# Which experts' gate-up rows are kept as bfloat16 for the second expert pass, and the order of that pass

### What does this kernel compute?

```python
x = x + 0.5 * ffn(layernorm(x))       # pass (inv) 0
x = x + causal_attention(layernorm(x))  # one head of 128
x = x + 0.5 * ffn(layernorm(x))       # pass (inv) 1, the same weights

def ffn(tokens):                      # T = 2048, H = 1024, I = 512
    topk_idx, topk_w = route(tokens)  # 4 of 32 experts
    h = silu(tokens @ gate_w[e].T) * (tokens @ up_w[e].T)   # per expert e
    mixed = sum over the 4 picks of topk_w * (h @ down_w[e].T)
    return mixed + shared_expert(tokens)                    # width 1024
```

### Which lines change?

The bfloat16 copy `gcache` now holds experts 29, 30 and 31. It is written in pass one by SyncE's queue from the buffers that hold these experts, one store each, issued once the buffer's load has landed and behind all of the pass's down rows. GpSimd waits for a store before the indirect load of that expert's second slot. In pass two the experts are taken in reverse, so that these three are the first; the eight casting copies of expert 16 between the passes are gone, and expert 16 is loaded from f32 in both passes.

```diff
--- before.py
+++ after.py
@@ -35,7 +35,8 @@
 GN = [len(range(b, NG, NL)) for b in range(NL)]
 VIRT = 128
 EARLY = 22
-CGU = (16,)
+CGU = (29, 30, 31)
+EXPERT = (range(NG), range(NG - 1, -1, -1))
 XB = 5
 MX = 5
 NX = 7
@@ -48,7 +49,7 @@
     "s_x0", "s_x1", "s_x2", "s_x3", "s_x4", "s_x5", "s_x6", "s_x7", "s_bias", "s_w", "s_rw", "s_pool", "s_pe", "s_dve", "dv",
     "ln_mv", "ln_m", "ln_q", "ln_rs", "ln_sc", "ln_x", "ln_tr", "ln_cp",
     "rt_mm", "rt_sg", "rt_sel", "rt_rk", "rt_ab", "rt_r", "rt_row",
-    "w_gu0", "w_gu1", "w_dn0", "w_dn1", "w_cv", "w_cg",
+    "w_gu0", "w_gu1", "w_dn0", "w_dn1", "w_cv", "w_wb0", "w_wb1", "w_wb2",
     "sh_g", "sh_u", "sh_act", "sh_mul", "sh_d", "sh_acc",
     "xs_a", "xs_b",
     "sp_x0", "sp_x1", "sp_x2", "sp_x3", "sp_x4", "sp_tr", "sp_xt",
@@ -1203,7 +1204,7 @@
 
     def pool_sp_x(g, inv, k, bound):
         b = k % XB
-        j = 3 * ORDER[k][0] + ORDER[k][1]
+        j = 3 * EXPERT[inv][ORDER[k][0]] + ORDER[k][1]
         if k >= XB:
             g.wait_ge(S["sp_tr"], NSCHED * inv + k - XB + 1)
         g.indirect_dma_start(
@@ -1218,24 +1219,14 @@
                             in_=wall[128 * e:128 * (e + 1), 8192 + 1024 * c:
                                      8192 + 1024 * (c + 1)]).then_inc(S["w_cv"], 16)
 
-    def pool_convert_gu(g, lo, hi):
-        for n in range(lo, hi):
-            e = CGU[n]
-            for c in range(8):
-                g.dma_start(out=gcache[128 * n:128 * (n + 1), 1024 * c:1024 * (c + 1)],
-                            in_=wall[128 * e:128 * (e + 1), 1024 * c:
-                                     1024 * (c + 1)]).then_inc(S["w_cg"], 16)
-
-    def pool_sp_gu(g, inv, e):
+    def pool_sp_gu(g, inv, p):
+        e = EXPERT[inv][p]
+        src = wall[128 * e:128 * (e + 1), 0:8192]
         if inv == 1 and e in CGU:
             n = CGU.index(e)
-            if n == 0:
-                g.wait_ge(S["w_cg"], 128 * len(CGU))
-            g.dma_start(out=wL[e % NL][:, 0:8192],
-                        in_=gcache[128 * n:128 * (n + 1), :]).then_inc(S[f"sp_wg{e % NL}"], 16)
-            return
-        g.dma_start(out=wL[e % NL][:, 0:8192],
-                    in_=wall[128 * e:128 * (e + 1), 0:8192]).then_inc(S[f"sp_wg{e % NL}"], 16)
+            g.wait_ge(S[f"w_wb{n}"], 16)
+            src = gcache[128 * n:128 * (n + 1), :]
+        g.dma_start(out=wL[p % NL][:, 0:8192], in_=src).then_inc(S[f"sp_wg{p % NL}"], 16)
 
     def pool_sp_dn(g, inv, e):
         if inv == 0 and e < EARLY:
@@ -1243,8 +1234,10 @@
                         in_=wall[128 * e:128 * (e + 1), 8192:12288]).then_inc(
                             S[f"sp_wd{e % NL}"], 16)
 
-    def pool_sp_over(g, e, i, bound):
-        j = 3 * e + i
+    def pool_sp_over(g, inv, e, i, bound):
+        j = 3 * EXPERT[inv][e] + i
+        if inv == 0 and i == 1 and e in CGU:
+            g.wait_ge(S[f"w_wb{CGU.index(e)}"], 16)
         g.indirect_dma_start(
             out=wL[e % NL], out_offset=None, in_=wall,
             in_offset=IndirectOffsetOnAxis(idxwi[:, j:j + 1], 0),
@@ -1288,7 +1281,7 @@
                 e, i = ORDER[m - 1]
                 if i < 2:
                     g.wait_ge(S["sp_d"], 2 * J)
-                    pool_sp_over(g, e, i + 1, bound)
+                    pool_sp_over(g, inv, e, i + 1, bound)
                 elif e + NL < NG:
                     g.wait_ge(S["sp_d"], 2 * J)
                     pool_sp_dn(g, inv, e + NL)
@@ -1309,7 +1302,6 @@
             for a in range(2):
                 pool_shared_w(g, a, 8192, 12288, "dn")
             pool_convert(g, 0, EARLY)
-            pool_convert_gu(g, 0, 1)
 
     def pool_program(g):
         pool_setup(g)
@@ -1368,8 +1360,14 @@
             else:
                 sy.wait_ge(S["sp_d"], 2 * (NSCHED * inv + ORDER.index((e - NL, 2)) + 1))
             sy.dma_start(out=wL[e % NL][:, 8192:12288],
-                         in_=wcache[128 * e:128 * (e + 1), :]).then_inc(
+                         in_=wcache[128 * EXPERT[inv][e]:128 * (EXPERT[inv][e] + 1), :]).then_inc(
                              S[f"sp_wc{e % NL}"], 16)
+
+    def sp_write_back(sy):
+        for n, e in enumerate(CGU):
+            sy.wait_ge(S[f"sp_wg{e % NL}"], 16 * (e // NL + 1))
+            sy.dma_start(out=gcache[128 * n:128 * (n + 1), :],
+                         in_=wL[e % NL][:, 0:8192]).then_inc(S[f"w_wb{n}"], 16)
 
     def sp_merge(sy, inv):
         sy.wait_ge(S["xs_a"], 96 * (inv + 1))
@@ -1402,6 +1400,8 @@
             sp_ln(sy, 2 * inv)
             sp_spill(sy, inv)
             sp_down_rows(sy, inv)
+            if inv == 0:
+                sp_write_back(sy)
             sp_merge(sy, inv)
         sy.wait_ge(S["y_st"], 16 * TT)
 
```

### Where does the old version spend its time?

How to read it: one execution, slowest core, us unless ns; L and a number is a source line. 1 busy time by engine, 2 the same in 40 slices (tenths; PEclk the granted TensorE clock), 3 DMA queues, 4 the chain that set the end, 5 groups by cost and what they waited for, 6 DMA issues and landing times.

```text
span 2298.4 us, 30132 instructions; the slowest of 8 cores (2252.6 to 2298.4 us)
## 1 busy us (share of the span) xinstructions
PE 1717.5 (75%) x9739; PEld 852.2 (37%) x9739; DVE 866.9 (38%) x1497; ACT 565.5 (25%) x910; POOL 654.4 (28%) x772
## 2 busy tenths in 40 slices
PE   3999787778778998932475899888888988889400
PEld 3444343334334444411222444344444444444200
DVE  5575222212222222228567666222222222222256
ACT  6111122212221222216735400022222222222100
POOL 3000233333333443310350000144443444343100
PEclk9999989888998999975686799999999999999755
DMA  9999999999999899759799999989999999998398
GB/s 243 146 136 146 163 190 190 188 189 193 192 196 192 221 213 231 224 134 326 221 126 126 136 130 143 210 171 235 230 226 244 205 229 213 225 234 232 132 307 326
DMA packets 134182, 460.40 MB, mean 200 GB/s; under 512 B 46212, under 2 KB 46340, under 8 KB 116626
## 3 DMA queue, kind: packets, MB, share of 16 engines
q0 software_dynamic: 97968, 307.48, 73.6%
q1 hardware_dynamic: 33890, 142.62, 20.0%
q10 hardware_dynamic: 2176, 8.39, 1.2%
HBM read 1393.69 MB, written 160.43 MB: 676 GB/s over the span
## 4 chain that ended last, share of the span: by engine, by line
PE 44%; DMA 42%; DVE 7%; issue 4%; ACT 1%; ACTq 0%; SPq 0%; DVEq 0%; POOL 0%; POOLq 0%
DMA wT<-wall,idxwi 20%; PE pa L405 10%; PE pa L416 8%; PE pb L385 8%; DMA wT<-pout_d 8%; DMA x_sb<-wall,idxwi 5%; DMA xfm<-wall,idxwi 5%; PE pa L301 4%; PE pa L313 4%; PE pb L331 4%; DVE x_sb L988 2%; PE pb L355 2%; DMA x_sb<-x 1%; DMA xfm<-wall 1%; PE pb L364 1%
## 5 line engine op out<-in xcount | busy, mean ns | idle before, releaser
L957 DVE COPY hfm<-pb 128x512 bf16<-128x512 bf16 x192 | 81.5, 425 | 842.2 <-PE pb L364 811.8
L405 PE MATMUL pa<-wT,xgT 128*128 128x512 bf16 x912 | 246.4, 419 | 122.2 <-DMA wT<-wall,idxwi 120.1
L1123 ACT ACTIVATE sG<-pa 128x512 bf16<-128x512 f32 x192 | 114.6, 597 | 551.0 <-PE pa L405 543.2
L416 PE MATMUL pa<-wT,xgT 128*128 128x512 bf16 x912 | 219.2, 384 | 0.0
L385 PE MATMUL pb<-wT,hfm 128*128 128x512 bf16 x912 | 215.4, 379 | 0.0
L972 DVE TENSOR_TENSOR sG<-pa,sG 128x512 bf16<-128x512 f32 x192 | 132.8, 692 | 217.9 <-PE pa L416 210.0
L988 DVE SCALAR_TENSOR_TENSOR x_sb<-wT,w4a,x_sb 128x1024 f32<-128x1024 f32 x128 | 164.4, 1284 | 99.0 <-DMA wT<-pout_d 88.5
L405 PEld LDWEIGHTS pa<-wT,xgT 128*128 128x128 bf16 x912 | 92.5, 104 | 255.2 <-issue 169.7
L1209 POOL DMA_INDIRECT xln<-xln_d,rowi x78 | 80.3, 1030 | 249.0 <-issue 126.7
L1113 ACT COPY spool<-pb 128x512 f32<-128x512 f32 x156 | 91.3, 586 | 231.4 <-PE pb L385 231.4
L405 PE MATMUL pa<-xfm,xgT 128*128 128x512 bf16 x336 | 96.6, 439 | 68.9 <-DMA xfm<-wall,idxwi 61.5
(11 more groups left out here) (235 smaller groups left out, 2360.9 us busy)
## 6 DMA issues: line engine op xcount, KB each, us to landing
wT<-wall POOLq DMA_DIRECT2D x38, 2048.0 KB
wT<-pout_d SPq DMA_DIRECT2D x22, 2048.0 KB, 16.4
wcache<-wall POOLq DMA_DIRECT2D x128, 256.0 KB, 121.3
xfm<-wall POOLq DMA_DIRECT2D x13, 2048.0 KB
wT<-wcache SPq DMA_DIRECT2D x25, 1024.0 KB
x_sb<-wall POOLq DMA_DIRECT2D x12, 2048.0 KB
wT<-pout_d SPq DMA_DIRECT2D x20, 1024.0 KB, 14.1
wT<-wall POOLq DMA_DIRECT2D x13, 1024.0 KB
```

Of the source, the lines that this page charges most:

```text
L405: i_ = te.matmul(pGU[k % 2][:, 0:512], xT[:, 128 * kk:128 * (kk + 1)], wL[b][:, 512 * kk:512 * (kk + 1)], start=(kk == 0), stop=(kk == KC ...
L416: i_ = te.matmul(pGU[2 + k % 2][:, 0:512], xT[:, 128 * kk:128 * (kk + 1)], wL[b][:, 4096 + 512 * kk:4096 + 512 * (kk + 1)], start=(kk == 0 ...
L1123: s.activation(out=sG[:, 512 * q:512 * (q + 1)], in_=pGU[q][:, 0:512], func=AF.Silu).then_inc(S["sp_act"], 1)
```

### What were the times without the change?

| what | value |
|---|---|
| median of 3 runs | 2306.99 us (2302.19 to 2376.61) |
| the profiled execution | 2299.97 us |
| its span, slowest core | 2298.4 us (cores 2252.6 to 2298.4) |
| TensorE busy | 1717.5 us, 75% |
| VectorE, ScalarE, GpSimd busy | 38%, 25%, 28% |
| software queue (GpSimd), bytes and share of 16 engines | 307.48 MB, 73.6% |
| hardware queue (SyncE) | 142.62 MB, 20.0% |
| chain that ended last, by engine | PE 44%, DMA 42%, DVE 7% |

### What was expected?

The prediction took the DMA engines to be the limit in both expert passes, with TensorE closely behind. Its terms, 4 - 8 + 6 = +2 us from a fast 2302 to 2307 us, gave 2306 us, range 2288 to 2326 us.

### Faster or slower?

New time over old: 1.0097, so slower.

| | before | after |
|---|---|---|
| median | 2303.35 us (6 runs) | 2324.62 us (6 runs, 2320.93 to 2326.31) |
| ratio to before | | 1.0097, 95% interval 1.0081 to 1.0113 |
| span, slowest core | 2298.4 us | 2323.7 us |
| span, mean of the cores | 2280.6 us | 2310.3 us |

The change makes the kernel 21 us slower, 0.97%, clear of noise. In some executions the cores of one die show a lower granted clock and the time is some per cent longer, so the ratios and traces here leave such executions out, while the medians hold them. A note on the kernel: in pass one the down rows of experts 0 to 21 are cast on their way in as well, and only those of experts 22 to 31 come from the bfloat16 copy.

A forecast was written before the change was run, and what follows sets the result against it.

The forecast's parts named there:

- The tail: End of pass one: three stores, about 20 us of DMA time, mostly fit into 32 us of idle DMA time; 4 us added.
- The wait of several slots' lead: Tail of pass one: stores' landings are waited for several slots ahead of the buffer's next use, but GpSimd stands still meanwhile.
- The one rival that the prediction named: Tail of pass one: store waits line up with last casting loads, about 45 us added, 2352 us; slower by over 2%: 0.04.
- The start of pass two: First loads of pass two without casts: TensorE's 7.4 us wait for the second expert's rows goes; 8 us removed.
- the rest of the saved DMA time: Start of pass two: fourth and fifth loads still start from TensorE's progress, so DMA time saved beyond the wait ends as idleness.
- The middle of pass two: Expert 16 in pass two: losing its cast-free load, where two experts took 36.4 us, costs 6 us.

### Why the prediction failed at the tail of pass one

The prediction was 2306 us, a sum of +4 us at the tail of pass one, -8 us at the start of pass two and +6 us in its middle. Measured were 2324.6 us against 2303.4 us, ratio 1.0097 (1.0081 to 1.0113). The time lies just inside the stated range of 2288 to 2326 us, but a change of 21 us isn't the one of 2 us that was forecast.

**The tail, forecast +4 us, measured +20.0 us (73.7 to 93.7 us, mean of eight cores): the failed step, and the main cause of the slowdown.** The kernel writes three experts' gate-up rows from their buffers to HBM at the tail of pass one, 6.3 MB in three stores on SyncE's queue, and GpSimd waits for each before the next indirect load into its buffer. The prediction counted 32 us of idle DMA time from 940 to 1000 us in the trace before and put the 20 us of stores there. The idle time was there and the order was wrong. The stores left at 935 to 947 us on the slowest core, beside the last casting load and the indirect loads of the next slots; the idle time came later. In the trace after, the share is 1.01 from 940 to 960 us while TensorE works 6.02 of 20 us.

What the runs showed, as lengths of that tail (slots 84 to 95 of the pass's 96) on the same measure, with nothing in pass one changed: 73.9 us. Waits with stores of 64 KB: 79.6 us. Full stores without any wait: 87.8 us. Both, which is the change: 93.1 us when it was run again on a second chip, where an unchanged pass one has a tail of 73.4 us. The two parts, 5.7 and 13.9 us, make 19.6 us, and both together are 19.2 us. The bytes are the larger part and the wait the smaller one. The whole times agree within their intervals: from the kernel without stores to the changed one the ratio rises from 1.0039 to 1.0121, and 0.0082 of 2280 us is 19 us, with some 8 us either way.

The bytes hurt through the small transfers beside them. Each slot but an expert's first waits for an indirect load. With full stores that nobody waits for, the one of slot 90 landed after 29.7 to 31.8 us, and after 5.5 to 11.5 us without stores on the same chip. With the stores held back until the last casting load had landed, the one of slot 92 took 15.75 us on the slowest core, where it took 6.2 us on a core of the kernel without stores, and the tail was still 9.1 us longer. By the Trainium skill, DMA: Bandwidth & Descriptors, section "Issuing engines are not separate DMA queues", transfers started from different engines run on the same 16 DMA engines and interleave. The traces agree: the stores are on SyncE's queue and the loads that they slowed on GpSimd's.

**The wait of several slots' lead.** The prediction said that a landing is waited for several slots ahead of the buffer's next use, and that GpSimd would stand. It stood 25.7 us on the slowest core. The lead there was some 22 us: GpSimd arrived at about 928 us for slot 88, four slots ahead, and that slot would have begun 8.4 us, its step in the kernel before, behind slot 87's start at 942.0 us. Waiting for the issue, for the landing and for the indirect load behind it took 7.3 + 18.4 + 11.5 us, 37.2 in all, so the lead was real and too short. With the first store issued earlier the tail was 88.7 us, close to the 87.8 us of no waits at all. The one rival that the prediction named, waits lining up with the last casting loads and 45 us added, was right on the place and in part on the mechanism: the wait is worth 5 to 6 us of the tail's loss, and running beside the last casting load about 5 us of the bytes' 14.

**The start of pass two, forecast -8 us, measured -2.3 us on the cores' mean in the step from the first to the second slot, and -0.2 us by slot 40: a second term that was wrong.** The first three gate-up loads of pass two read a bfloat16 copy instead of f32, so the DMA casts nothing there. The wait of 7.4 us that the forecast removed stood on two of eight cores, the profiled one among them; the mean step was 6.3 us before and 4.0 us after. With no cast-free load at all and no casts of expert 16 between the passes it was 4.1 us on another chip, so the cast-free loads themselves have shown no gain here. The forecast that the rest of the saved DMA time would end as idleness held: in the 100 us up to pass two's first slot the DMA share fell from 1.02 to 0.64 while TensorE worked 90.9 and 90.8 us.

**The middle of pass two, where expert 16's cast-free load was given up, forecast +6 us, measured +4.5 us** over slots 40 to 50 (66.6 to 71.1 us). On the slowest core the one step of 36.4 us for two experts became 44.2 and 41.1 us. Taking away the copy of expert 16 alone gave 69.2 us there, on another chip, and a whole time that can't be told from before (1.0009, 0.9979 to 1.0038). In seven kernels without the cast-free load the stretch took 68.8 to 70.4 us, 2 to 4 us more than the 66.6 us with it. The mechanism held, the size was smaller.

**What stays open.** With the reversed order and the cast-free first loads, but no stores and no waits for them, the kernel took 1.0039 (1.0020 to 1.0059) of before, 5 to 13 us, of which the slots of the first two traces show 4.5 us. Whether the reversed order has a share in it wasn't tried. The traces don't name what ScalarE waited for in the kernel with stores of 64 KB, so the path of the wait's 5.7 us is known only in part.

### What carries over to other kernels?

Idle DMA time can be used only if the work can start when the idleness does: lay the issue time of the new transfer beside the windows, not its bytes beside their sum. Where slots wait for tiny transfers, large background copies can cost them time even with no dependence at all, here 14 us for 6.3 MB, so count the waits that are open while the copy is in flight. And read a wait from all cores before it enters a sum: a wait of the slowest core can be that core's alone.

### What did the runs show of the hardware?

The indirect load ahead of a slot took 2.17 us from issue to landing at a DMA share of 0.14 and 15.75 us with three 2 MB stores in flight on the hardware queue; with a casting load in flight too, it took 31.77 us. A store of 64 KB on the hardware queue took 13.6 us with a casting load of GpSimd's queue in flight and down rows ahead of it, and 1.8 us once the casting load had landed. And GpSimd could stand for 24.5 us while TensorE waited at most 5.9 us for the load behind it, which is issued four slots ahead; the tail of that core was 84.1 us still, 10 us over the mean without stores.
